# Transposes of a float32 embedding kernel issued in TensorE's transpose mode

### What does this kernel compute?

```python
f_ix = jnp.arange(F)[None, :]
linear_term = fm_bias + lin_w[f_ix, idx].sum(axis=1)
e = fm_emb[f_ix, idx]
s = e.sum(axis=1)
fm_out = linear_term + 0.5 * ((s * s).sum(axis=-1) - (e * e).sum(axis=(1, 2)))
d = dnn_emb[f_ix, idx].reshape(B, F * E)
h = jax.nn.relu(d @ W1 + b1)          # 416 -> 64
h = jax.nn.relu(h @ W2 + b2)          # 64 -> 32
dnn_out = (h @ W3 + b3)[:, 0]
comb = jnp.stack([fm_out, dnn_out], axis=1)
return jax.nn.sigmoid((comb @ Wf + bf)[:, 0])
```

### Which lines change?

The identity product `direct_wide.T @ ident` is written as `nc.tensor.transpose`, which issues it with the instruction's transpose mode on. The same is done for the `field` unit. The operands, the destination, the waits and the signals stay the same. The turns of pool visits, which multiply by `to_sample`, stay ordinary matmuls.

```diff
@@ def turn(k)
                     for j in range(tiles):
-                        last = nc.tensor.matmul(xt[k % 2][0:D_ROWS, j * P:(j + 1) * P], lhsT=direct_wide[:, t + j, :],
-                                                rhs=ident[:], start=True, stop=True)
+                        last = nc.tensor.transpose(xt[k % 2][0:D_ROWS, j * P:(j + 1) * P], direct_wide[:, t + j, :],
+                                                   ident[:])
                 elif kind == "field":
                     pe.wait_ge(last_field_squared, 1)
-                    last = nc.tensor.matmul(xt[k % 2][0:ROW + 1, 0:P], lhsT=last_field[:], rhs=ident[:],
-                                            start=True, stop=True)
+                    last = nc.tensor.transpose(xt[k % 2][0:ROW + 1, 0:P], last_field[:], ident[:])
```

### Where does the old version spend its time?

The page is one execution under the profiler, slowest core; times in us unless marked ns, Lnnn a source line. Parts: engine busy times, 40 slices in busy tenths (PEclk is TensorE's granted clock), DMA queues, the critical chain, the costliest instruction groups (busy, mean ns, idle before and its releaser), DMA issues.

```text
span 146.1 us, 2584 instructions
## 1 busy us (share of the span) xinstructions
PE 80.3 (55%) x454; PEld 56.1 (38%) x455; DVE 114.3 (78%) x421; ACT 33.9 (23%) x75; POOL 104.1 (71%) x121
## 2 busy tenths in 40 slices
PE   0010000003303030018999999999899979999792
PEld 0000000002202020016887666776667656766441
DVE  3699999999999998499666997989699759855231
ACT  3300000000000000003233535335443534334341
POOL 5877777777777777777777777777777777777600
PEclk9999999999999999999999999999999999999999
DMA  3233211111111111111111111111111111111000
GB/s 75 18 59 63 43 14 19 17 15 14 13 17 13 14 14 14 19 16 19 14 14 14 15 17 18 12 14 14 14 16 14 21 14 14 18 16 13 12 7 2
DMA packets 7745, 2.82 MB, mean 19 GB/s; under 512 B 5863, under 2 KB 7703, under 8 KB 7725
## 3 DMA queue, kind: packets, MB, share of 16 engines
q0 software_dynamic: 3424, 1.81, 11.4%
q10 hardware_dynamic: 2864, 0.44, 1.7%
q1 hardware_dynamic: 1437, 0.37, 1.4%
HBM read 2.60 MB, written 0.01 MB: 18 GB/s over the span
## 4 chain that ended last, share of the span: by engine, by line
POOL 58%; issue 20%; PE 15%; DMA 3%; ACT 1%; DVE 1%; DVEq 0%
POOL direct L410 36%; POOL pool L410 22%; PE xt L909 5%; PE sums L950 4%; DMA direct<-in_rows,direct_row 2%; PE end_bank L962 1%; DMA idx_first<-in_r_idx 1%; PE end_bank L970 1%; PE xt L897 1%; PE sums L934 1%; PE sums L920 1%; PE tables L976 1%; ACT h L1044 1%; ACT ends L1050 1%; PE sums L942 0%
## 5 line engine op out<-in xcount | busy, mean ns | idle before, releaser
L410 POOL DMA_INDIRECT direct<-in_rows,direct_row x61 | 58.7, 962 | 19.3 <-issue 18.3
L410 POOL DMA_INDIRECT pool<-in_rows,pool_row x45 | 42.5, 944 | 13.7 <-issue 13.7
L1039 ACT COPY x<-xt 114x512 f32<-114x512 f32 (+3 forms) x37 | 19.2, 519 | 47.2 <-PE xt L897 26.4
L909 PE MATMUL xt<-to_sample,pool 128*114 128x256 f32 x106 | 28.4, 389 | 0.1
L950 PE MATMUL sums<-x,w_win 114*82 114x256 f32 x106 | 27.3, 378 | 0.0
L782 DVE TENSOR_SCALAR to_sample<-tables,sample 128x256 f32<-128x256 f32 x53 | 25.1, 474 | 0.0
L909 PEld LDWEIGHTS xt<-to_sample,pool 128*114 128x114 f32 x106 | 17.6, 177 | 6.9 <-issue 3.1
L950 PEld LDWEIGHTS sums<-x,w_win 114*82 114x82 f32 x106 | 15.8, 151 | 5.8
L780 DVE TENSOR_SCALAR tables<-tables,got_field 128x6 f32<-128x6 f32 x53 | 11.8, 223 | 5.1 <-issue 2.6
L897 PE MATMUL xt<-ident,direct_wide 128*114 128x128 f32 x32 | 6.9, 346 | 15.7 <-DVE direct_wide L819 13.8
L631 DVE TENSOR_TENSOR to_slot<-slot_i,tables 128x3072 bf16<-128x3072 uint32 x4 | 13.4, 3343 | 0.0
(11 more groups left out here) (148 smaller groups left out, 116.5 us busy)
## 6 DMA issues: line engine op xcount, KB each, us to landing
direct<-in_rows SPq DMA_DIRECT2D x192, 0.1 KB
direct<-in_rows ACTq DMA_DIRECT2D x64, 0.1 KB
direct<-in_rows,direct_row POOLq DMA_INDIRECT x61, 2.4
pool<-in_rows,pool_row POOLq DMA_INDIRECT x45, 2.4
w_win<-in_W ACTq DMA_DIRECT2D x17, 24.0 KB
idx<-in_r_idx SPq DMA_DIRECT2D x1, 208.0 KB, 3.3
w_rows<-in_W SPq DMA_DIRECT2D x1, 88.0 KB
single_row<-direct_row SPq DMA_DIRECT2D x2, 0.5 KB
```

The source lines that it names most:

```text
L410: nc.gpsimd.indirect_dma_start(out=rows, out_offset=None, in_=rows_dram, in_offset=bass.IndirectOffsetOnAxis(ap=numbers, axis=0)).then_inc ...
L909: last = nc.tensor.matmul(xt[k % 2][0:X_ROWS, j * SPAN:(j + 1) * SPAN], lhsT=pool[:, v, TURN], rhs=to_sample[:, m % AHEAD, j, :], start=Tr ...
L1039: nc.scalar.copy(x[k % 2][0:rows, 0:width], xt[k % 2][0:rows, 0:width]).then_inc(x_kept, 1)
```

### How long did it take before?

| | before |
|---|---|
| time, median of 3 | 147.47 us (147.47 to 148.53) |
| profiled execution, its own time | 147.96 us |
| profiled execution, span | 146.1 us |
| PE busy | 80.3 us (55%), 454 instructions |
| PE weight loads busy | 56.1 us (38%), 455 instructions |
| VectorE busy | 114.3 us (78%) |
| ScalarE busy | 33.9 us (23%) |
| GpSimd busy | 104.1 us (71%) |
| L897 PE matmuls (`direct` turns) | 32 records, 6.9 us, mean 346 ns |
| L897 weight loads | 32 records, 5.3 us, mean 226 ns |

### Did it help?

The kernel now needs 2.0% more time.

The changed kernel takes 150.89 us (median of four executions, 150.23 to 151.47) against 148.0 us (147.47 to 148.64) for the kernel before on the same chip. The ratio is 1.0197 with a 95% interval of 1.0149 to 1.0244: slower by 1.5 to 2.4%.

The account below looks back on a forecast made before the run. GpSimd's fetches were taken to bound the kernel until about 118 us, then TensorE with ScalarE's passes between; 147.47 less 0.65 us gives 146.8, stated as 146.9 since part of 0.25 may hide in ScalarE's copies, range 146.1 to 148.1.

Parts of the forecast that it names:

- whatever the change saves before 119.46 is swallowed by that wait: TensorE idles 0.92 us at 119.46 awaiting the seventh pair of tiles; savings before it count nothing, only later turns do.
- a third of each turn on the end's path: Turns from 119.46 on, of 0.66, 0.45, 0.43 and 0.34 us, lose 0.25, 0.15, 0.15 and 0.1 us.
- 0.65 expected: Total saving in us from the seventh pair, two single tiles and last field; nothing added, about 1 us of room.
- The rival of the prediction: TensorE's first half-pace stretch lasts some 6 us longer: end 0.5 us later, 149 us with slow tail; slower by over 1%: 0.14.
- four as the prediction counted: Four units of turns were said to fall into TensorE's first 6 us of this work, run at half pace.
- The row of 0.92 us of idle time: TensorE's wait at 119.46 for the seventh pair of tiles, taken to swallow any earlier saving.

### Why was the prediction wrong?

**Forecast 146.9 us, within 146.1 to 148.1; measured 150.89 us.** The main cause: the transposes put TensorE further ahead of GpSimd's fetches, it stood idle longer before the seventh pair of tiles (2.91 us against 0.92 in the profiled executions; 0.73 of these 1.99 us is the transposes' own, the rest differs from one execution to the next), its granted clock fell from 1.00 to 0.50 in that idle time, and the products behind it ran at half pace on the path that sets the end. The number that shows it: with all transposes in place and the idle time filled with fourteen products whose result nothing reads, the kernel took 148.15 us against 148.56 us for the kernel before beside it (ratio 0.9972, 0.9925 to 1.0020), where the change as it is had a ratio of 1.0197. All twelve executions of kernels with transposes in the first six pairs and that idle time unfilled had a mean clock of 0.986 or less; of the kernel before, 10 of 38 had 0.988 or less.

**The step that failed** was "whatever the change saves before 119.46 is swallowed by that wait". The saving did become idle time, as foreseen, but idle time on TensorE was put at no cost, and it has one here: the first-layer products right behind the wait took 1.91 us in place of 1.03. With transpose mode in the first six pairs alone, none of it on the path to the end, the kernel took 151.53 us (ratio 1.0251). In its profiled execution the clock was at 0.50 from 119 to 122 us, although the last transpose lay 16 us back and TensorE had been busy with ordinary products for the whole of 104 to 116 us. The reverse holds too: without a single transpose, with about as long an idle time (3.29 us) made by leaving out sums of zeros ahead of it, the kernel took 150.39 us against 148.56 (ratio 1.0114, 1.0001 to 1.0226) and showed the same half pace. Less work, no transposes, slower.

**The sizes of the saving were right.** The prediction took off a third of each turn on the end's path: 0.25, 0.15 and 0.15 us, and 0.1 for the last field's. With transpose mode in the seventh pair, the two single tiles and the last field alone the turns fell from 0.66 to 0.41, from 0.45 to 0.30 twice, and from 0.41 to 0.27 us at full pace, and the kernel took 147.51 us against 148.06 us. The medians differ by 0.55 us of the 0.65 expected, though the interval of the ratio (0.9979, 0.9942 to 1.0015) doesn't exclude no gain. One of two records goes and the other keeps its length: at half pace, the next group starts 0.43 us after a pair's turn in place of 0.85. The Trainium skill, in "TensorE: Matmul & The Clock Gate", section "Terms", gives transpose mode as 4 times faster for float32; the traces here show twice, start to start, and they decide.

**The clock was named as the way to lose, but at the wrong place.** The rival of the prediction was that the first rise of the clock, near 71 us, would come some 6 us later since transposes leave TensorE less busy. It did not: half pace ended at about 71.4 us before and 71.9 us after, and as early as 69.4 us in another profiled kernel with all the transposes. (Three turns lie in that stretch of the kernel before, not four as the prediction counted.) The fall came 48 us later, at the very wait the prediction had taken for harmless. The row of 0.92 us of idle time was read as slack, and its other side, what the clock does in a longer one, was not asked.

**Were the transposes themselves to blame?** The runs don't need that for the loss: the clock fell in a kernel without transposes, stayed at 1.00 from 116 to 143.5 us in a profiled execution with all of them and no idle time, and stayed at 1.00 through a tail in which all turns were transposes. The Trainium skill says in "TensorE: Matmul & The Clock Gate", section "Part 4: PE-mode transpose", that work in transpose mode doesn't count as busy time for the clock gate in the same way and that full rate doesn't engage for it. Here transposes among ordinary products ran at full pace: behind a pair's turn the next group starts after 0.25 us at the clock of 1.00 and 0.43 us at 0.50. That they add something to how often the clock falls isn't excluded: six of ten executions had fallen with ordinary products and 0.87 us less work, against twelve of twelve with the transposes. The same page of the Trainium skill, section "What's actually happening", has an idle TensorE go to half rate. Of the six profiled executions with 2.1 us or more of idle time before the seventh pair, three agree (2.30, 2.91 and 3.29 us, the clock falling while TensorE stood idle), two fell only 1.3 us after work resumed (2.12 and 3.37 us), and one kept 1.00 (2.35 us).

**What stays open.** About half of the loss in the profiled execution of the change, 1.24 of 2.46 us of span, came from a second fall at 140 us; about 1 us more of that execution's time lies outside the span and is not explained either. In the profiled executions of all other kernels, some with these transposes and some with an earlier fall, the tail ran at full pace until about the last product. With three products added in the tail's waits it read 1.00 as well, but the median, 150.21 us, doesn't prove that they were the reason. How long an idle time brings a fall, and in which executions, stays open too. Of the remaining lag, 0.64 us is fetches that ran later in that one execution, not the change.

### What carries over to other kernels?

In this kernel a wait downstream did not simply absorb what was saved upstream of it on TensorE. Ask how long the engine will stand idle there, and work out what the products behind the wait would cost at half pace. Here filling the wait with products nobody reads made the same change safe, and changing only the part on the end's path avoided the loss. Where the effect strikes in some executions only, look at the mean clock of every execution; a single profile can show either case.

### What did the runs show that was not expected?

- The kernel before falls at times too: 10 of 38 executions had a mean clock of 0.988 or less, and those took 148.63 to 151.87 us. Its profiled execution, with 0.92 us of idle time, was not one of them, so where these fell isn't known.
- Idle times of like length ended differently: 2.30 us with the clock at 0.50, 2.35 us with the clock at 1.00, and after 2.12 and 3.37 us it fell only when TensorE had been working again for 1.3 us.
- The idle time varies by itself. The load of the indices landed after 3.3 us in the profile before and 2.7 us in the profile after, which started TensorE's work 0.6 us earlier. An early fetch instruction on GpSimd took 1.81 us in one and 2.47 us in the other, where most take 0.94; with it the last fetches came 0.65 us later. These two explain 1.26 of the 1.99 us by which the idle time grew between the two profiles. The transposes' own share there is 0.73 us. It is not the same in every execution: TensorE's work from the first turn to this wait took 53.28 us in the profile before and 52.55 us in that of the change, but 50.95 us in another kernel with all the transposes, in which the first half pace ended by 69.4 us and not at 71.9. With ordinary products in the first six pairs and transposes behind them it took 53.85 us.
